# Attention inside a fused layer: V becomes the stationary operand, the probabilities move

### Which function is being tuned?

```python
x = x + xattn(layernorm(x), ctx)      # below
x = x + ffn(layernorm(x))             # expert of the largest router logit, times its probability
# xattn:
q, k, v = q_tokens @ Wq.T, kv_tokens @ Wk.T, kv_tokens @ Wv.T      # 16 heads of DK = 8
attn = softmax(einsum('bhqd,bhkd->bhqk', q, k) / sqrt(DK))
out = einsum('bhqk,bhkd->bhqd', attn, v)                           # heads side by side
return out @ Wo.T
```

### What was edited?

The product with V is turned round. V is laid out block by block with 32 columns for four heads (two head pairs by eight columns, zeros where the head isn't that half's); it is stationary, and 128 columns of exponentials move. Each of the four chunks writes its own 32 partitions of the bank. A second set of four matmuls with a stationary block of ones (`head_ones`) gives the denominators for each output. The output so comes out transposed, with two sets of 128 columns of which a half counts for each row: the transpose and the copy go, and the projection is two matmuls with Wo masked by parity. VectorE's inversion and scaling are over 256 columns. GpSimd's copy of V (`v_now`) goes, and the attention iterations are all written out.

```diff
-VC = 2 * DK + 2
+VC = 4 * DK
...
         def pipeline(eng, iteration, steady, loop_end, end):
-            for i in range(steady):
-                iteration(i)
-            turns = (loop_end - steady) // 2
-            with eng.Fori(0, turns) as i:
-                iteration(2 * i + steady)
-                iteration(2 * i + steady + 1)
-            for i in range(steady + 2 * turns, end):
+            for i in range(end):
                 iteration(i)
...
                     for c in range(C):
-                        for m in range(2):
-                            n = 2 * c + m
-                            last = mm(bank[4][j * S:(j + 1) * S, n * VC:(n + 1) * VC], p_t[:, j, n * S:(n + 1) * S],
-                                      v_now[:, c, m, :] if j else v_diag[:, ds(b - 2, 1), c, m, :], start=True, stop=True)
+                        mm(bank[4][c * VC:(c + 1) * VC, j * P:(j + 1) * P], v_diag[:, b - 2, c, :], p_t[:, j, c * P:(c + 1) * P],
+                           start=True, stop=True)
+                    for c in range(C):
+                        last = mm(bank[4][c * VC:(c + 1) * VC, (2 + j) * P:(3 + j) * P], head_ones[:, :], p_t[:, j, c * P:(c + 1) * P],
+                                  start=True, stop=True)
...
-                    nc.tensor.transpose(bank[6][:, 0:P], o_sb[:, :], ident[:, :]).then_inc(ot_done, 1)
...
-                    mm(bank[7][:, 0:D], o_t[:, :], wo[:, :], start=True, stop=True).then_inc(proj_done, 1)
+                    for par in range(2):
+                        last = mm(bank[7][:, 0:D], o_t[:, par * P:(par + 1) * P], wo_par[:, par, :], start=par == 0, stop=par == 1)
+                    last.then_inc(proj_done, 1)
...
-                    act.wait_ge(ot_done, p - 1)
-                    go(o_t[:, :], bank[6][:, 0:P], ACT.Copy).then_inc(ot_out, 1)
...
-                    v.reciprocal(den[:, :, :], weighted[:, :, 2 * DK:VC]).then_inc(den_done, 1)
+                    v.reciprocal(den[:, :], bank[4][:, 2 * P:4 * P]).then_inc(den_done, 1)
...
-                    v.tensor_tensor(o_sb[:, :].rearrange("p (n m d) -> p n m d", n=2 * C, m=2),
-                                    weighted[:, :, 0:2 * DK].rearrange("p n (m d) -> p n m d", m=2),
-                                    den[:, :, :].unsqueeze(3).to_broadcast([P, 2 * C, 2, DK]), ALU.mult).then_inc(o_done, 1)
+                    after(dve, proj_done, o)
+                    v.tensor_tensor(o_t[:, :].rearrange("p (a j q) -> p j a q", a=2, j=2),
+                                    bank[4][:, 0:2 * P].rearrange("p (j a q) -> p j a q", j=2, a=2),
+                                    den[:, :].rearrange("p (j a q) -> p j a q", j=2, a=2), ALU.mult).then_inc(o_done, 1)
```

More of the change, by code:

```diff
@@ L88, in build @@
         k_diag = sb("k_diag", [D, HP, TOK])
-        v_diag = sb("v_diag", [P, B, C, 2, VC])
+        v_diag = sb("v_diag", [P, B, C, VC])
+        head_ones = sb("head_ones", [P, VC])
+        wo_par = sb("wo_par", [D, 2, D])
         q_par = sb("q_par", [D, 2, 2, S])
         s_max = sb("s_max", [P, 2, HP])
-        v_now = sb("v_now", [P, C, 2, VC])
         xn = sb("xn", [P, TILES, D])
@@ L95, in build @@
         p_t = sb("p_t", [P, 2, HP * S])
-        den = sb("den", [P, 2 * C, 2])
-        o_sb = sb("o_sb", [P, D])
-        o_t = sb("o_t", [D, P])
+        den = sb("den", [P, 2 * P])
+        o_t = sb("o_t", [D, 2 * P])
         stats2 = sb("stats2", [P, 6])
@@ L168, in build @@
         k_diag_in = [sem("k_diag_in0"), sem("k_diag_in1")]
-        v_now_done = sem("v_now_done")
+        wo_done = sem("wo_done")
         q_par_done, s_done, max_done, sub_done = sem("q_par_done"), sem("s_done"), sem("max_done"), sem("sub_done")
         st_done, exp_done, pv_done = sem("st_done"), sem("exp_done"), sem("pv_done")
-        den_done, o_done, ot_done, ot_out, proj_done = (
-            sem("den_done"), sem("o_done"), sem("ot_done"), sem("ot_out"), sem("proj_done"))
+        den_done, o_done, proj_done = (
+            sem("den_done"), sem("o_done"), sem("proj_done"))
         xm_done, stats2_done, moments2_done, vare_done, rstd2_done, nshift_done, xn2_done = (
@@ L257, in build, with place_v @@
         Q_BANKS = (1, 7, 5, 5)
-        def place_v(g, m, half, par):
+        def place_v(g, m, half):
             n = g * GB + m
-            dst = v_diag[half * S:(half + 1) * S, n:n + GB - 1:2, :, par, half * DK:(half + 1) * DK]
-            src = bank[V_BANKS[g]][m * S:(m + 1) * S, :].rearrange("p (t c m h d) -> p t c m h d", t=GT, m=2, h=2, d=DK)[:, :, :, half, par, :]
+            dst = v_diag[half * S:(half + 1) * S, n:n + GB - 1:2, :, half * 2 * DK:(half + 1) * 2 * DK]
+            src = bank[V_BANKS[g]][m * S:(m + 1) * S, :].rearrange("p (t c h d) -> p t c h d", t=GT, c=C, h=2)[:, :, :, half, :]
             return dst, src
@@ L335, in v_moved @@
             def v_moved(groups):
-                pe.wait_ge(v_out, 8 * groups)
+                pe.wait_ge(v_out, 4 * groups)
             pe.wait_ge(still_set, 1)
@@ L398, in half_step @@
                         after(pe, o_done, p - 1)
-                    else:
-                        pe.wait_ge(v_now_done, p)
                     for c in range(C):
-                        for m in range(2):
-                            n = 2 * c + m
-                            last = mm(bank[4][j * S:(j + 1) * S, n * VC:(n + 1) * VC], p_t[:, j, n * S:(n + 1) * S],
-                                      v_now[:, c, m, :] if j else v_diag[:, ds(b - 2, 1), c, m, :], start=True, stop=True)
+                        mm(bank[4][c * VC:(c + 1) * VC, j * P:(j + 1) * P], v_diag[:, b - 2, c, :], p_t[:, j, c * P:(c + 1) * P],
[3 more added lines that the diff above has]
+                                  start=True, stop=True)
                     last.then_inc(pv_done, 1)
@@ L414, in iteration @@
                 project_later(p, 0)
-                if valid(p - 2, TILES):
-                    if not valid(2 * p - 2, B):
-                        pe.wait_ge(o_done, p - 1)
-                    nc.tensor.transpose(bank[6][:, 0:P], o_sb[:, :], ident[:, :]).then_inc(ot_done, 1)
                 if valid(p - 3, TILES):
@@ L431, in iteration @@
                 if valid(p - 2, TILES):
-                    pe.wait_ge(ot_out, p - 1)
+                    pe.wait_ge(o_done, p - 1)
+                    if at(p, 2):
+                        pe.wait_ge(wo_done, 2)
                     after(pe, logit_done, p - LAG_ROUTE + 1)
-                    mm(bank[7][:, 0:D], o_t[:, :], wo[:, :], start=True, stop=True).then_inc(proj_done, 1)
+                    for par in range(2):
+                        last = mm(bank[7][:, 0:D], o_t[:, par * P:(par + 1) * P], wo_par[:, par, :], start=par == 0, stop=par == 1)
+                    last.then_inc(proj_done, 1)
                 if at(p, TILES):
@@ L540, in move_v @@
                     for half in range(2):
-                        for par in range(2):
-                            go(*place_v(g, m, half, par), ACT.Copy).then_inc(v_out, 1)
+                        go(*place_v(g, m, half), ACT.Copy).then_inc(v_out, 1)
             def move_xt(g):
@@ L681, in _ @@
             normalise(1)
-            weighted = bank[4][:, 0:2 * C * VC].rearrange("p (n w) -> p n w", w=VC)
             def largest(b, j):
@@ L907, in prepare_v @@
                 r = slice(h * S, (h + 1) * S)
-                alone(g_.memset(v_diag[r, :, :, :, (1 - h) * DK:(2 - h) * DK].rearrange("p b c m d -> p (b c m) d"), 0.0))
-                alone(g_.memset(v_diag[r, :, :, :, 2 * DK:VC], 0.0))
-                alone(g_.memset(v_diag[r, :, :, :, 2 * DK + h:2 * DK + h + 1], 1.0))
+                alone(g_.memset(v_diag[r, :, :, (1 - h) * 2 * DK:(2 - h) * 2 * DK].rearrange("p b c d -> p (b c) d"), 0.0))
+                alone(g_.memset(head_ones[r, (1 - h) * 2 * DK:(2 - h) * 2 * DK], 0.0))
+                alone(g_.memset(head_ones[r, h * 2 * DK:(h + 1) * 2 * DK], 1.0))
             def invert(g):
@@ L932, in _ @@
             pool.wait_ge(const_in, 16)
+            for par in range(2):
+                g_.tensor_scalar(wo_par[:, par, :], wo[:, :], parity[:, par:par + 1], 0.0, ALU.mult, ALU.add).then_inc(wo_done, 1)
             pool.wait_ge(q_out, 1)
@@ L946, in iteration @@
                     zero_k(2 * p)
-                if at(p, 1):
-                    pool.wait_ge(v_out, 8)
                 if at(p, GT + 1):
-                    pool.wait_ge(v_out, 8 * GROUPS)
                     pool.wait_ge(q_out, GROUPS)
[L952 to L955, removed]
                 if at(p, GT - 1):
@@ L1022 @@
         "wv": c(np.asarray(L0_xattn_Wv).T),
-        "wo": c(np.asarray(L0_xattn_Wo).T.reshape(C, 2, 2, DK, D).transpose(0, 2, 1, 3, 4)).reshape(D, D),
+        "wo": c(np.asarray(L0_xattn_Wo).T),
         "wr": c(np.asarray(L0_ffn_Wr)),
```

### What does the profiler show before the change?

One profiled execution on the slowest core, in us unless ns is written; L12 is line 12 of the kernel. 1 busy time (PEld: TensorE's weight loads), 2 busy tenths in 40 slices (PEclk: granted clock), 3 DMA queues, 4 the chain that ended last, 5 costly groups with the idle time before them and its releaser, 6 DMA issues.

```text
span 198.0 us, 4651 instructions
## 1 busy us (share of the span) xinstructions
PE 170.1 (86%) x1308; PEld 132.1 (67%) x1309; DVE 121.8 (62%) x389; ACT 95.6 (48%) x306; POOL 99.7 (50%) x174
## 2 busy tenths in 40 slices
PE   7589999999999999999999985395989989979800
PEld 3365666767777777777777863233989989868700
DVE  6593895756676677667766657942366756644410
ACT  8436866244433444444334637431656657555400
POOL 8473774633434333434342222037777777778760
PEclk9957999999999999999999855558899999999985
DMA  5942000058980000000000000002321211123100
GB/s 124 222 107 51 21 0 2 0 80 213 430 360 15 9 5 14 14 14 14 14 14 14 16 15 29 27 7 48 58 52 46 49 44 51 30 52 41 49 15 0
DMA packets 7326, 11.70 MB, mean 59 GB/s; under 512 B 1494, under 2 KB 5721, under 8 KB 7056
## 3 DMA queue, kind: packets, MB, share of 16 engines
q1 hardware_dynamic: 5840, 8.92, 15.4%
q0 software_dynamic: 1472, 2.61, 6.2%
HBM read 8.61 MB, written 2.59 MB: 57 GB/s over the span
## 4 chain that ended last, share of the span: by engine, by line
PE 59%; DMA 11%; issue 10%; DVE 9%; POOL 4%; ACT 2%; DVEq 1%; SPq 1%; POOLq 0%; ACTq 0%
PE bank L404 17%; PE bank L384 13%; PE bank L393 7%; DMA gathered<-x_mid,from_row 6%; PE bank L486 5%; DMA kv_in<-in_kv_in 4%; PE bank L495 4%; PE bank L434 3%; PE bank L314 2%; POOL out_x L991 2%; PE bank L418 2%; PE bank L333 2%; PE bank L320 1%; DVE s_sub L692 1%; PE bank L428 1%
## 5 line engine op out<-in xcount | busy, mean ns | idle before, releaser
L562 ACT ACTIVATE p_t<-bank 128x512 f32<-128x512 f32 x32 | 19.1, 597 | 36.4 <-PE bank L393 36.4
L687 DVE TENSOR_REDUCE s_max<-bank 128x8 f32<-128x512 f32 x32 | 22.1, 690 | 22.3 <-PE bank L384 22.3
L384 PE MATMUL bank<-k_diag,q_par 128*128 (+1 forms) x64 | 32.6, 594 | 0.0
L985 POOL DMA_INDIRECT gathered<-x_mid,from_row x23 | 22.9, 997 | 17.2 <-DVE from_row L826 10.5
L486 PE MATMUL bank<-xf_t,w_now 128*128 128x128 f32 x184 | 26.0, 287 | 2.8 <-issue 1.5
L991 POOL DMA_INDIRECT out_x<-res,to_row x23 | 23.8, 1035 | 7.4 <-issue 5.5
L393 PEld LDWEIGHTS bank<-consts,s_sub 128*128 128x128 f32 x128 | 15.8, 141 | 16.5 <-issue 15.3
L629 ACT ACTIVATE k_diag<-bank,w_now 128x128 f32<-128x128 f32 x92 | 26.2, 374 | 0.6 <-PE bank L486 0.6
L486 PEld LDWEIGHTS bank<-xf_t,w_now 128*128 128x128 f32 x184 | 23.5, 200 | 3.9 <-issue 2.0
L495 PE MATMUL bank<-w,k_diag 128*128 x184 | 24.8, 278 | 0.4 <-ACT k_diag L629 0.4
L939 POOL TENSOR_TENSOR q_par<-q_t,consts 128x128 f32<-128x128 f32 x32 | 12.8, 400 | 22.3 <-PE bank L384 17.2
(11 more groups left out here) (110 smaller groups left out, 276.8 us busy)
## 6 DMA issues: line engine op xcount, KB each, us to landing
w<-in_w SPq DMA_DIRECT2D x1, 2064.0 KB, 9.1
w<-in_w SPq DMA_DIRECT2D x1, 2048.0 KB, 13.6
x_mid<-rows SPq DMA_DIRECT2D x16, 66.0 KB, 1.6
rows<-in_x SPq DMA_DIRECT2D x1, 768.0 KB, 10.2
kv_in<-in_kv_in SPq DMA_DIRECT2D x1, 576.0 KB, 8.4
k_diag<-k_t SPq DMA_DIRECT2D x8, 64.0 KB, 2.3
b<-in_b SPq DMA_DIRECT2D x1, 512.0 KB, 4.6
gathered<-x_mid,from_row POOLq DMA_INDIRECT x23, 2.6
```

The lines of the kernel that those rows point to most:

```text
L384: mm(bank[j][:, :], q_par[:, j, :, :], k_diag[:, :, ds(b * S, S)], start=True, stop=True).then_inc(s_done, 1)
L562: go(p_t[:, j, :], bank[2 + j][:, :], ACT.Exp, scale=float(DK) ** -0.5).then_inc(exp_done, 1)
L687: v.reduce_max(s_max[:, j, :], bank[j][:, :].rearrange("p (h k) -> p h k", h=HP), AX.X).then_inc(max_done, 1)
L985: g_.indirect_dma_start(out=gathered[:, j, :], out_offset=None, in_=x_mid, in_offset=bass.IndirectOffsetOnAxis(ap=from_row[:, j:j + 1].bit ...
```

### What were the times without the change?

| | before |
|---|---|
| median (three runs) | 199.47 us (198.97 to 199.59) |
| profiled execution, span | 198.0 us |
| TensorE matmul busy | 170.1 us, 86% |
| TensorE weight load busy | 132.1 us, 67% |
| VectorE busy | 121.8 us, 62% |
| ScalarE busy | 95.6 us, 48% |
| GpSimd busy | 99.7 us, 50% |
| chain that ended last, product with V (L404) | 17% of the span |
| the same, scores (L384) | 13% |
| the same, transposes (L393) | 7% |

### What did the forecast say?

TensorE was taken to bound the attention loop. Product about -1.5 us, transpose -4.2 (half may stay), projection +3.4 and loop end perhaps -0.7 were summed to -0.9 to -3.0 us: 197.0 us, range 184 to 215.

### Did it help?

The kernel now needs 2.6% more time.

The changed kernel takes 204.47 us (median of 4, 203.0 to 205.67) against 199.22 us (4 runs, 198.12 to 199.59): 1.026 times as long, 95% interval 1.022 to 1.031. It is slower; 197.0 us was predicted, with a range that did hold 204.47.

What follows compares the result with a forecast made beforehand.

Steps and rivals of the forecast that it cites:

- about +0.3 us per pair ... this stays hidden: VectorE's two operations widened to 256 columns: about +0.3 us per pair of blocks, hidden as the output was ready 0.5 us early.
- the one way to slower that the prediction named: Product with V: strips do not overlap, each takes 1.8 instead of 1.04 us, about +22 us; slower overall got 0.38.
- nine slots: Product with V: sixteen instructions of 0.11 us overlap into nine slots, about 1.0 us against 1.04, about -1.5 us over 32 blocks.
- The removed transpose: Output transpose in the attention loop goes: -0.26 us x 16 = -4.2, of which the array shape change may keep half.
- The doubled projection: Projection in the attention loop doubles: +0.21 us x 16 = +3.4 us.
- The drain: End of the attention loop: last projections no longer wait for a transpose and a ScalarE copy, perhaps -0.7 us.
- Writing the loop out: Attention loop: iterations already written out keep the same 5.6 us pace, so writing out the rest should give nothing.
- TensorE set the pace before the change: Attention loop before the change: TensorE is the limit, busy 45.02 of 45.02 us, VectorE 31.54.

### Why was the prediction wrong?

**The main cause.** The change made VectorE's inversion of the softmax denominators sixteen times as wide, 256 columns for 16, and the inversion pays by the column: 1.75 us instead of 0.26. TensorE may write the next tile's product only once VectorE has inverted and scaled the last tile's out of the same bank, so it waited 0.75 us in a tile, 13.4 us in all. With the inversion alone replaced by a copy of the same columns (the output is then multiplied by the denominators) the kernel took 189.1 us: 15.4 below the changed kernel and 10.4 below the 199.5 of the kernel before, beside which it ran. With half of the columns copied it took 193.24 us. The inversion of 256 columns turned a gain of about 10 us into a loss of 5. The 10 us are what the turned product would bring if the inversion cost no more than a copy; no run here divides that cheaply.

**The step that failed: "about +0.3 us per pair ... this stays hidden".** The prediction priced VectorE's two wider operations, inversion and scaling, by the rows of a reduction and a multiplication. For the multiplication that was right: 0.28 to 0.41 us. For the inversion it was not: +1.49 us, so that the two brought 1.62 us a tile. The trace before the change held this operation at two sizes: 0.13 to 0.15 us for one column, in the routing, and 0.257 us for 16. That is 7 to 9 ns a column, and by it 2.0 to 2.3 us for 256 columns, an estimate that is 0.3 to 0.6 us too high, but enough to see that 0.5 us would not hide it; the prediction did not use these rows. Between 128 and 256 columns each column cost 6.25 ns, four times the copy's 1.5 ns. The Trainium skill says in VectorE: DVE Perf Modes, "First, the fixed hardware budget", that Reciprocal runs on an iterated divide with a repeat count of 8. That passage gives no time; what this case shows is about 4 times a copy's time per column, by these two figures, and not 8. The 0.5 us by which the output had been ready early were read correctly; an extra of 1.6 us could not hide in them. That the range, up to 215 us, held 204.47 is luck: the one way to slower that the prediction named was a product in single file on TensorE, and the slowdown came from VectorE.

**The step that was too small: nine slots.** A strip is the 32 of 128 output partitions that one chunk writes. The prediction let only the second of a strip's two passes run beside the first of the next strip's, so nine slots of 0.11 us for sixteen instructions, 1.0 us for a product. The chain of the changed kernel shows 0.58 us: the eight instructions that make the denominators take 0.22 us, two of the 0.11 us that one such instruction takes in single file, so four strips ran abreast. With all chunks put on one strip the sixteen took 1.86 us. That is close to the 1.8 us of the prediction's strongest way to slower, in which strips do not overlap; with four strips it did not come. The Trainium skill, TensorEngine Tiling (Array Packing), "Key Properties", says that different tiles run loads and matmuls in parallel; this case agrees, 1.86 us on one strip against 0.58 on four.

**What TensorE gained and why it did not show.** By the chains, a tile (two blocks) on TensorE lost 2 x (1.04 - 0.58) = 0.92 us in the product and 0.07 in the transpose and the small matmuls (0.26 + 0.12 + 0.17 before, 0.32 + 0.16 after), and gained 0.68 - 0.42 = 0.26 in the projection: 5.63 - 0.73 = 4.90. The kernel with the copy takes 4.91 a tile, the changed one 5.73. The gain was spent waiting: the changed kernel's path goes from the product over the scores, VectorE's maximum and subtraction and the inversion to the scaling and back to the product. By the list of instructions one such round starts with the product at 97.24 us, then scores from 98.20, maximum 99.27, subtraction 100.01, inversion 100.61, scaling 102.42 and the next product at 102.97, 5.73 us later. So removing 1.33 us of VectorE's work per tile (1.746 - 0.414) with the copy gave 0.82; then TensorE was the limit again, at 44.49 busy of 45.02 us.

**The removed transpose.** The prediction wrote off half of its 0.26 us because the change of array shape would remain. More remained: 0.07 us is what the transpose and the small matmuls together lost, as the matmul that now stands right behind the product went from 0.12 to 0.32 us. The doubled projection was +0.26 for the predicted +0.21.

**The drain.** -0.7 us was predicted for the end of the loop, where the transpose and the ScalarE copy of the output are gone. Next to nothing of it came: from the last inversion to the first gather the kernel before took 16.83 us, and with the inversion replaced by a copy it was 16.74. In the kernel before the last projection had ended at 118.27 us, behind its transpose and copy, but the addition that takes it up began only at 118.75, when ScalarE had put the row before away; so the transpose and the copy were not on the path. The inversion is on it: the changed kernel took 17.85 us there.

**What was right.** Writing the loop out does nothing that can be measured: the kernel before with its iterations written out took 1.002 times the time (0.998 to 1.005). And TensorE set the pace before the change, busy 45.02 of 45.02 us in a stretch of the loop.

**What stays open.** Of the 3.8 us between the profiled runs 0.9 lie in the expert layer, which the change does not touch; the granted clock's mean there was 0.88 against 0.91. This goes with the clock of the run and not with the change: the kernel before with its loop written out took 66.87 us there at 0.88, the changed kernel with the copy 66.36 at 0.91 (67.31 changed, 66.40 before). Why the clock differs from run to run stays open.

### What carries over to other kernels?

When an operand order is turned round, look at every operation behind it whose free size changes, and price each by a row of the same operation at two sizes: a reciprocal, a copy and a reduction over the same columns do not cost the same. Look for both sizes in the trace at hand; here they were in it. Inverting the denominators where they are narrow, before they are spread over columns, should keep the gain; no run here tried it. When a gain on the busiest engine appears to vanish, look for the wait that starts just behind it, and check a named releaser against the code: the engine that ended 0.03 us later is not always the one that was waited for.

### What was not expected of the hardware?

- VectorE's inversion: 0.13 to 0.15, 0.257, 0.946 and 1.746 us for 1, 16, 128 and 256 float32 columns on 128 partitions; the copy of 128 and 256 takes 0.226 and 0.414 us.
- Four 32-column strips ran fully abreast in float32, two instructions to a strip: eight instructions with 128 moving columns in 0.22 us against 0.87 us on one strip. The first eight of a product take 0.36 us on four strips and 0.99 on one, so about 0.13 us more than the next eight in both cases; what they pay for is not shown.
